# Reordered tail of the node pass and token stage of a graph and slice-attention kernel: token division moved forward, softmax division moved back

## What was changed

At the end of the main pass, VectorE handles the last tile's (d's) degree, mean and normalisation before it scales tile b's slice weights, and TensorE runs tile b's transposes before tile d's logits. The token division and the eight transposes of the divided tokens move into the main pass's block; `p_tok` is divided straight out of PSUM and the transposed tokens are copied by two engines. Eight `ident` matmuls (six before) stand ahead of the transposes and eight behind them. In the token stage the 12 and the 8 `keep` matmuls around the transposes go, the scale of the scores goes into the exponential, the softmax's division is done on the rows of `mix` with row sums from eight one-column matmuls, the copies of q/k/v, of `vw` and of `mix` are shared by two engines, and later `keep` counts change.

```diff
@@ -106,6 +106,7 @@
         ident = sb(whole, "ident", [P, P])
         ones = sb(whole, "ones", [P, P])
         tok = sb(whole, "tok", [P, 4, D])
+        tT = sb(whole, "tT", [P, DH, HG])
         wfx = sb(whole, "wfx", [P, DH, HG])
         mix = sb(whole, "mix", [P, 4, D])
         with ExitStack() as graph:
...
@@ -610,6 +611,7 @@
     tot = sb(scope, "s_tot", [P, 2, H])
     inv = sb(scope, "s_inv", [P, 2, H])
     sw = sb(scope, "s_sw", [P, HG])
+    den = sb(scope, "s_den", [P, 2, 4])
 
     one_idx = sb(scope, "g_idx", [P, 1], U32)
     row_idx = sb(scope, "g_row_idx", [P, 1], U32)
@@ -685,6 +687,9 @@
     fx_in = sem("s_fx_in")
     fx_ok = sem("s_fx_ok")
     tok_ok = sem("s_tok_ok")
+    tokT_ps = sem("s_tokT_ps")
+    tT_ok = sem("s_tT_ok")
+    turned_tok = p_tok[:, :, :].rearrange("p (h a) d -> p h (a d)", h=DH)
 
 
     S_HT, S_HTC, S_OWN, S_OWNADD = 10 - CPT, 11 - CPT, 15 - CPT, 16 - CPT
@@ -1234,6 +1239,8 @@
                 copy_swT(act, *divmod(d, TPT))
             with act.Else():
                 general_act(act)
+            act.wait_ge(tokT_ps, 1)
+            nc.scalar.activation(tT[:, 1, :], turned_tok[:, 1, :], ACT.Copy).then_inc(tT_ok, 1)
 
         @block.vector
         def _(dve):
@@ -1312,17 +1319,25 @@
                 steps(b, S_MIN)
                 steps(c, S_XN)
                 steps(d, S_OWNADD)
-                steps(b, S_INV, S_SW)
+                steps(b, S_INV)
                 steps(d, S_DEG, S_XS, S_STATS, S_AGGR)
                 steps(c, S_MIN)
-                steps(d, S_XN, S_MIN)
+                steps(d, S_XN)
+                steps(b, S_SW)
                 steps(c, S_INV, S_SW)
-                steps(d, S_INV, S_REAL, S_SW)
+                steps(d, S_MIN, S_INV, S_REAL, S_SW)
             with dve.Else():
                 general_dve(dve)
             dve.wait_ge(tok_ps, TILES)
-            nc.vector.tensor_copy(tok[:, :, :], p_tok[:, :, :]).then_inc(tok_ok, 1)
+            nc.vector.tensor_scalar(den[:, 0, :], p_tok[:, :, D - 1], 1e-5, None, ALU.add).then_inc(tok_ok, 1)
             dve.wait_ge(tok_ok, 1)
+            nc.vector.reciprocal(den[:, 1, :], den[:, 0, :]).then_inc(tok_ok, 1)
+            dve.wait_ge(tok_ok, 2)
+            nc.vector.tensor_tensor(tok[:, :, :], p_tok[:, :, :], den[:, 1, :].rearrange("p (j a) -> p j a", a=1).to_broadcast((P, 4, D)),
+                                    ALU.mult).then_inc(tok_ok, 1)
+            dve.wait_ge(tokT_ps, 1)
+            nc.vector.tensor_copy(tT[:, 0, :], turned_tok[:, 0, :]).then_inc(tT_ok, 1)
+            dve.wait_ge(tT_ok, 2)
 
         @block.tensor
         def _(pe):
@@ -1401,29 +1416,34 @@
                 steps(c, S_LG)
                 steps(a, S_TOK)
                 steps(d, S_XT)
-                steps(b, S_TOK)
+                steps(b, S_TOK, S_SWT)
                 steps(d, S_LG)
-                steps(b, S_SWT)
                 steps(c, S_TOK, S_SWT)
                 steps(d, S_TOK, S_SWT)
             with pe.Else():
                 general_pe(pe)
-            for _ in range(6):
+            for _ in range(8):
                 nc.tensor.matmul(p_x[:, 0:P], ident[:, :], ident[:, :], start=True, stop=True)
 
-
-def token_stage(nc, scope, sb, ps, sem, wfx, w_q, w_k, w_v, w_out, ident, tok, mix,
+            pe.wait_ge(tok_ok, 3)
+            for j in range(4):
+                for h in range(DH):
+                    e = nc.tensor.transpose(turned_tok[:, h, j * P:(j + 1) * P], tok[:, j, h * P:(h + 1) * P], ident[:, :])
+            e.then_inc(tokT_ps, 1)
+            for _ in range(8):
+                nc.tensor.matmul(p_x[:, 0:P], ident[:, :], ident[:, :], start=True, stop=True)
+
+
+def token_stage(nc, scope, sb, ps, sem, wfx, w_q, w_k, w_v, w_out, ident, ones, tT, mix,
                 b_out, mid, bo, bo_in, sl, sl_in):
 
     wqkv = sb(scope, "t_wqkv", [C, 3, C])
     wo = sb(scope, "t_wo", [C, H, D])
-    den = sb(scope, "t_den", [P, 2, 4])
-    tn = sb(scope, "t_tn", [P, 4, D])
-    tT = sb(scope, "t_tT", [P, DH, HG])
     tokT = sb(scope, "t_tokT", [C, HG])
     qkv = sb(scope, "t_qkv", [C, 3, HG])
     sc = sb(scope, "t_sc", [G, H, G])
-    sm = sb(scope, "t_sm", [G, 3, H])
+    most = sb(scope, "t_most", [G, H])
+    share = sb(scope, "t_share", [P, 4])
     aT = sb(scope, "t_aT", [G, H, G])
     vw = sb(scope, "t_vw", [G, H, D])
     p_a = ps(scope, "tp_a", [P, 2, 512])
@@ -1431,12 +1451,30 @@
     p_c = ps(scope, "tp_c", [P, 512])
     p_vw = ps(scope, "tp_vw", [P, 4, 512])
     w_in = sem("t_w_in")
-    mm = sem("t_products")
-    el = sem("t_elementwise")
+    tokT_ps = sem("t_tokT_ps")
+    tokT_ok = sem("t_tokT_ok")
+    qkv_ps = sem("t_qkv_ps")
+    q_ok = sem("t_q_ok")
+    k_ok = sem("t_k_ok")
+    v_ok = sem("t_v_ok")
+    sc_ps = sem("t_sc_ps")
+    most_ok = sem("t_most_ok")
+    sc_ok = sem("t_sc_ok")
     exped = sem("t_exped")
+    aT_ps = sem("t_aT_ps")
+    aT_ok = sem("t_aT_ok")
+    vw_ps = sem("t_vw_ps")
+    vw_ok = sem("t_vw_ok")
+    sum_ps = sem("t_sum_ps")
+    share_ok = sem("t_share_ok")
+    mix_ps = sem("t_mix_ps")
+    mix_ok = sem("t_mix_ok")
 
     def per_head(a):
         return a.rearrange("p (h a) -> p h a", a=1).to_broadcast((G, H, G))
+
+    def scores():
+        return p_c[0:G, :].rearrange("p (h k) -> p h k", h=H)
 
     with nc.Block() as block:
         @block.sync
@@ -1450,45 +1488,42 @@
 
         @block.vector
         def _(dve):
-
-            nc.vector.tensor_scalar(den[:, 0, :], tok[:, :, D - 1], 1e-5, None, ALU.add).then_inc(el, 1)
-            dve.wait_ge(el, 1)
-            nc.vector.reciprocal(den[:, 1, :], den[:, 0, :]).then_inc(el, 1)
-            dve.wait_ge(el, 2)
-            nc.vector.tensor_tensor(tn[:, :, 0:D], tok[:, :, :], den[:, 1, :].rearrange("p (j a) -> p j a", a=1).to_broadcast((P, 4, D)),
-                                    ALU.mult).then_inc(el, 1)
-            dve.wait_ge(mm, 1)
-            nc.vector.tensor_copy(tT[:, :, :], p_a[:, :, :]).then_inc(el, 1)
-            dve.wait_ge(mm, 2)
-            nc.vector.tensor_copy(tokT[:, :], p_c[0:C, :]).then_inc(el, 1)
-            dve.wait_ge(mm, 3)
-            nc.vector.tensor_copy(qkv[:, 0:2, :], p_a[0:C, :, :])
-            nc.vector.tensor_copy(qkv[:, 2, :], p_b[0:C, :]).then_inc(el, 1)
-
-            dve.wait_ge(mm, 4)
-            nc.vector.tensor_scalar(sc[:, :, :], p_c[0:G, :].rearrange("p (h k) -> p h k", h=H), C ** -0.5, None, ALU.mult).then_inc(el, 1)
-            dve.wait_ge(el, 7)
-            nc.vector.reduce_max(sm[:, 0, :], sc[:, :, :], AX_X).then_inc(el, 1)
-            dve.wait_ge(el, 8)
-            nc.vector.tensor_tensor(sc[:, :, :], sc[:, :, :], per_head(sm[:, 0, :]), ALU.subtract).then_inc(el, 1)
-            dve.wait_ge(exped, 1)
-            nc.vector.reduce_sum(sm[:, 1, :], sc[:, :, :], AX_X).then_inc(el, 1)
-            dve.wait_ge(el, 10)
-            nc.vector.reciprocal(sm[:, 2, :], sm[:, 1, :]).then_inc(el, 1)
-            dve.wait_ge(el, 11)
-            nc.vector.tensor_tensor(sc[:, :, :], sc[:, :, :], per_head(sm[:, 2, :]), ALU.mult).then_inc(el, 1)
-            dve.wait_ge(mm, 5)
-            nc.vector.tensor_copy(vw[:, :, :], p_vw[0:G, :, :].rearrange("p a (b d) -> p (a b) d", d=D)).then_inc(el, 1)
-            dve.wait_ge(mm, 6)
-            nc.vector.tensor_copy(aT[:, :, :], p_a[0:G, 0, :].rearrange("p (h g) -> p h g", h=H)).then_inc(el, 1)
-            dve.wait_ge(mm, 7)
-            nc.vector.tensor_copy(mix[:, :, :], p_vw[:, 0:2, :].rearrange("p a (b d) -> p (a b) d", d=D)).then_inc(el, 1)
-            dve.wait_ge(el, 15)
+            dve.wait_ge(tokT_ps, 1)
+            nc.vector.tensor_copy(tokT[:, :], p_c[0:C, :]).then_inc(tokT_ok, 1)
+            dve.wait_ge(qkv_ps, 1)
+            nc.vector.tensor_copy(qkv[:, 0, :], p_a[0:C, 0, :]).then_inc(q_ok, 1)
+
+            dve.wait_ge(sc_ps, 1)
+            nc.vector.reduce_max(most[:, :], scores(), AX_X).then_inc(most_ok, 1)
+            dve.wait_ge(most_ok, 1)
+            nc.vector.tensor_tensor(sc[:, :, :], scores(), per_head(most[:, :]), ALU.subtract).then_inc(sc_ok, 1)
+            dve.wait_ge(aT_ps, 1)
+            nc.vector.tensor_copy(aT[:, :, :], p_a[0:G, 0, :].rearrange("p (h g) -> p h g", h=H)).then_inc(aT_ok, 1)
+            dve.wait_ge(vw_ps, 1)
+            nc.vector.tensor_copy(vw[:, 4:8, :], p_vw[0:G, 2:4, :].rearrange("p a (b d) -> p (a b) d", d=D)).then_inc(vw_ok, 1)
+            dve.wait_ge(sum_ps, 1)
+            nc.vector.reciprocal(share[:, :], p_b[:, 0:4]).then_inc(share_ok, 1)
+            dve.wait_ge(share_ok, 1)
+            dve.wait_ge(mix_ps, 1)
+            nc.vector.tensor_tensor(mix[:, 0:2, :], p_vw[:, 0, :].rearrange("p (b d) -> p b d", d=D),
+                                    share[:, 0:2].rearrange("p (j a) -> p j a", a=1).to_broadcast((P, 2, D)), ALU.mult).then_inc(mix_ok, 1)
+            dve.wait_ge(mix_ok, 2)
 
         @block.scalar
         def _(act):
-            act.wait_ge(el, 9)
```

(63 more changed lines are left out.)

## What the kernel has to compute

```python
x = x + gnn(layernorm(x), weight, sl_w, sl_b, edges, edge_type)   # 212,500 edges, 8 relations
h = layernorm(x)
fx, xm = h @ W_fx + b_fx, h @ W_x + b_x                           # 8 heads of 64
sw = softmax((xm @ W_slice + b_slice) / temp)                     # per head: node x 64 slices
token = einsum(fx, sw) / (sw.sum(nodes) + 1e-5)                   # 64 slices x 64, per head
q, k, v = token @ W_q, token @ W_k, token @ W_v
attn = softmax(q @ k.T * 64 ** -0.5)
out = einsum(attn @ v, sw) @ W_out + b_out
x = x + out
```

## Where the time went without the edit

| | |
|---|---|
| time, median of 3 | 2481.69 us (2479.55 to 2484.1) |
| the profiled execution: time / span | 2481.9 us / 2479.8 us |
| PE busy | 2258.5 us (91%) |
| DVE / ACT / POOL busy | 1334.3 / 684.2 / 1671.1 us |
| last tiles without gathers, up to the token stage's first instruction | 2239 to 2281.8 us |
| token stage | 2281.8 to 2307.5 us |
| output pass | 2307.5 to 2477.5 us |

### Profiler output for the unedited kernel

One profiled execution on the slowest core, in us unless ns is written; L12 is line 12 of the kernel. 1 busy time (PEld: TensorE's weight loads), 2 busy tenths in 40 slices (PEclk: granted clock), 3 DMA queues, 4 the chain that ended last, 5 costly groups with the idle time before them and its releaser, 6 DMA issues. The chain is left out here.

```text
span 2479.8 us, 50370 instructions
## 1 busy us (share of the span) xinstructions
PE 2258.5 (91%) x13280; PEld 1955.5 (79%) x13280; DVE 1334.3 (54%) x4774; ACT 684.2 (28%) x2396; POOL 1671.1 (67%) x1797
## 2 busy tenths in 40 slices
PE   1578999999999999999999999999999999998999
PEld 0367888888888888888888888888888888886888
DVE  6645555655555555555555555555555655552322
ACT  6502332322323332232323323222323332212000
POOL 0077777777777777777777777777777777770550
PEclk9979999999999999999999999999999999999999
DMA  8643444444444444444444444444444444442992
GB/s 274 222 141 115 137 137 137 137 137 137 130 137 136 137 137 137 138 137 132 134 137 138 136 137 136 137 138 132 133 137 138 138 136 137 136 130 75 358 365 77
DMA packets 166731, 370.77 MB, mean 150 GB/s; under 512 B 38072, under 2 KB 83655, under 8 KB 166408
## 3 DMA queue, kind: packets, MB, share of 16 engines
q0 software_dynamic: 79968, 218.47, 30.8%
q1 hardware_dynamic: 72328, 135.72, 15.8%
q10 hardware_dynamic: 14112, 12.85, 1.5%
HBM read 302.67 MB, written 64.23 MB: 148 GB/s over the span
## 5 line engine op out<-in xcount | busy, mean ns | idle before, releaser
L1174 POOL DMA_INDIRECT a_rows<-table,a_idx x1649 | 1579.5, 958 | 502.3 <-issue 418.9
L1347 PEld LDWEIGHTS ap_chunk<-a_spot,a_rows 128*128 128x128 f32 x6664 | 877.8, 194 | 247.2 <-issue 107.6
L1347 PE MATMUL ap_chunk<-a_spot,a_rows 128*128 128x96 f32 x6664 | 912.2, 278 | 132.1 <-DMA a_rows<-table,a_idx 98.6
L1271 DVE TENSOR_TENSOR acc<-acc,ap_chunk 128x192 f32 x1666 | 584.8, 351 | 798.2 <-PE ap_chunk L1347 681.5
L1363 PE MATMUL ap_acc<-w_sb,acc 128*128 128x257 f32 x3136 | 762.9, 386 | 0.0
L1363 PEld LDWEIGHTS ap_acc<-w_sb,acc 128*128 128x128 f32 x3136 | 569.5, 192 | 67.0
L1252 DVE TENSOR_SCALAR a_spot<-a_count,keys 128x96 f32<-128x96 f32 x1666 | 346.1, 282 | 2.2 <-issue 1.6
L820 ACT ACTIVATE s_ex<-sp_lg,s_least 128x64 f32<-128x64 f32 x776 | 231.1, 324 | 346.5 <-DVE s_least L776 346.5
L804 ACT ACTIVATE s_xT<-sp_x 128x256 f32<-128x256 f32 x98 | 37.6, 383 | 721.3 <-PE sp_x L864 721.3
L886 PE MATMUL sp_tok<-s_xn,s_sw 128*128 128x256 f32 x784 | 190.9, 387 | 2.1 <-DVE s_sw L792 2.1
L1200 ACT ACTIVATE acc<-acc 128x2048 f32<-128x2048 f32 x91 | 173.9, 1912 | 38.1 <-DVE s_deg L747 35.6
(11 more groups left out here) (167 smaller groups left out, 1145.1 us busy)
## 6 DMA issues: line engine op xcount, KB each, us to landing
mid<-s_sx SPq DMA_DIRECT2D x98, 384.0 KB, 2.9
o_sl<-mid SPq DMA_DIRECT2D x98, 384.0 KB, 14.2
a_rows<-table,a_idx POOLq DMA_INDIRECT x1666, 2.8
p_x<-in_x SPq DMA_DIRECT2D x14, 896.0 KB, 7.3
table<-p_hn SPq DMA_DIRECT2D x14, 896.0 KB, 6.3
s_bs<-in_x SPq DMA_DIRECT2D x98, 128.0 KB, 3.4
s_hrow<-table SPq DMA_DIRECT2D x98, 128.0 KB, 4.1
out<-o_ot ACTq DMA_DIRECT2D x98, 128.0 KB, 5.3
```

What stands on the lines that cost most here:

```text
L1174: pool.indirect_dma_start(out=rows[:, c, :], out_offset=None, in_=table, in_offset=bass.IndirectOffsetOnAxis(ap=idx[:, k, c:c + 1], axis=0 ...
L1271: nc.vector.tensor_tensor(a, a, part.rearrange("p (a l) -> p a l", l=LOC), ALU.add).then_inc(added, 1)
L1347: e = nc.tensor.matmul(p_chunk[:, pair % BANKS, at:at + KEYS], rows[:, c, h * P:(h + 1) * P], spot[:, c, :], start=True, stop=True)
```

## A guess before measuring

Bound: a TensorE chain with hand-overs, about 45 us between last gathers and output pass, whose losses the kernel loses. Gains 1.6 + 1.2 less 0.8 for the clock make 2 us, so 2479.6 us; range 2475.5 to 2482.5 us.

## On the chip

The edit hardly moved the run time (+0.28%).

| | before | changed |
|---|---|---|
| median of 20 | 2480.55 us | 2487.85 us |
| lowest to highest | 2476.54 to 2484.41 | 2479.68 to 2492.74 |
| profiled execution: time / span | 2481.9 / 2479.8 us | 2486.06 / 2484.2 us |
| ratio, 95% interval | | 1.0028 [1.0022, 1.0035] |

The change makes the kernel slower by 0.28%, about 7 us. The output pass is the same in both traces, 169.47 us of TensorE. The two traced executions differ by 3.9 us before TensorE reaches the changed part at all: an identical block of 24 message passes starts at 2249.62 before and at 2245.70 in the changed kernel. So stages of two kernels are compared by their distance from that block and not from the span's start.

The account below looks back on a forecast made before the run.

Parts of the forecast that it names:

- The tail of the last tiles: End of main pass: new order saves about 3.6 us, thicker padding eats it, token stage starts near 2281.6 as before.
- The weights: Token stage: q/k/v products wait for all four loads, starting near 2288.8, not 2290.39; 1.6 us gained, some 4 us wait.
- The shared copies and the thinner padding: Token stage behind the q/k/v products: shorter padding and shared copies give about 1.2 us.
- The clock: At the new wait before q/k/v: about even odds that the granted clock falls, costing some 1.5 us.
- The case named for the other side: Token stage: clock falls in the new wait and again around the softmax, shared copies are given back; ends at 2483 us.

## Looking back

### Why the prediction was wrong

The main cause: in the changed kernel TensorE waits 4.04 us, idle, for the token stage's weights; behind that wait its granted clock falls from 2.4 to 1.2 GHz, and it stays there to the end of the stage, with 25 us in which the engine is busy without a gap. That costs 12.9 us. Filling the same wait with padding (matmuls nobody reads), and changing nothing else, took the kernel from 2487.85 to 2475.9 us; the q/k/v products started as late, and the rest of the stage took 15.63 us instead of 28.51.

Point by point:

- The tail of the last tiles. Forecast: the new order saves about 3.6 us, thicker padding before the barrier takes it back, and the token stage starts as before. Counted from the same block of matmuls, the last tile's token product starts 4.3 us sooner (20.46 us after the block, 24.78 before) and the stage 1.6 us sooner (30.59 after 32.17). The sum was 1.6 us too cautious. The forecast did not see that the new order opens a wait of 2.52 us ahead of the last tile's token product, behind which the clock fell for a moment (its 8 passes took 2.88 us, 1.99 before), nor that TensorE's own idle time ahead of the padding would shrink, from 2.05 us to 0.17 us.
- The weights. Forecast: the stage's first products can start 5.7 us earlier, but the four loads are issued no sooner, and the last lands 5.3 us after its issue, so q/k/v gain only 1.6 us and a wait of some 4 us arises. Measured: 5.3 us to landing, a wait of 4.04 us, q/k/v 7.17 us into the stage instead of 8.60, a gain of 1.4 us. This step held.
- The shared copies and the thinner padding. Forecast 1.2 us; at the full clock the part from q/k/v to the output pass took 15.63 us against 17.17, a gain of 1.5 us. This step held.
- The clock. This is the step that failed. The prediction saw that the clock might fall behind the new wait, gave it even odds and a cost of "some 1.5 us", beside one pair of passes that had taken 0.66 us behind 3.70 us of idle time. That is the size of the one fall in this stretch of the trace before, shown under this list: the group behind that pair took 3.20 us where 1.89 is usual, and the next one 1.88 us, at full speed. So the price took for granted that the clock comes back within some 3 us. The prediction carried 0.8 us into the sum; the term measured 12.9 us, because the clock did not come back. With 12.9 in place of 0.8 the forecast of 2479.6 us becomes 2491.7 us, or 2490.1 with the stage's earlier start (1.6 us): near the 2487.85 us measured, and on the right side. In the traces, stage start 1.6, q/k/v 1.4 and shorter rest 1.5 us gained and 12.9 us lost make 8.3 us more, against 7.3 us between the medians. The case named for the other side was a clock that falls in the wait and again in the thinner padding, at 2483 us. It named the right wait, but it was one fall that lasted, the padding that decided stands right behind the q/k/v products and not around the softmax, and the price was too small again.

The last tiles in the trace before; the first row stands ahead of the 3.70 us of idle time, the others behind it:

```profile
2258.51 1.89 PE L886 MATMUL sp_tok<-s_xn,s_sw 128*128 128x256 f32 x8
...
2264.55 3.20 PE L886 MATMUL sp_tok<-s_xn,s_sw 128*128 128x256 f32 x8
2267.58 1.88 PE L879 MATMUL ap_acc<-wxs,s_xT 128*128 128x512 f32 x4
```

Why one fall lasts 3 us and another 25: what TensorE does right behind the wait matters, and the padding there had been thinned by the same change. With 16 padding passes behind the q/k/v products, as before, instead of 10, the wait unchanged, the kernel took 2481.15 us, and the trace shows the clock back ahead of the scores. With that padding left thin and the later padding restored it took 2492.04 us. The return is partly luck: behind the same wait and the same 10 passes the clock was back at the scores in the one traced execution of that last kernel, and not in that of the changed kernel. The thin padding by itself does no harm: with the weights loaded ahead of time there was no wait, the clock stayed at 2.4 GHz through it, and the kernel took 2472.81 us.

The Trainium skill, page "TensorE: Matmul & The Clock Gate", section "HAM oscillation — how this bites in real kernels", describes matmul bursts between DMA waits of about 3 to 5 us, each wait followed by a start at the lower clock. On the fall the traces agree: each of the four traced executions with a wait of 4.0 to 4.2 us for the weights showed it, and the one with 0.47 us did not. Here a shorter wait was enough as well: behind the 2.52 us ahead of the last tile's token product the clock fell in six of seven traces. The same page, section "What's actually happening", says that the activity window is free-running, so that the same kernel can meet the transition at different points from run to run; that fits the same passes behind the same wait ending at either clock here, though no run shows the window itself.

What stays open: whether it is the number of passes behind the products or their density that decides about the return. The two were not varied apart, nor was the shape of the products, and how often the clock returns is judged by the times of the executions, since only one of each kernel was traced. A smaller edit was not tried either: the q/k/v products wait for `W_out` (512 KB), which they do not read, while their own three weights of 16 KB had landed within 0.2 us of TensorE falling idle. `W_out` is first read behind the scores, 5.0 us after the q/k/v products start when the clock is full, and it landed 4 us after TensorE fell idle. So by an estimate from these numbers a wait of its own there would have been over when TensorE reached it.

### What to carry to other kernels

Work moved ahead of a stage does not help beyond the load that the stage waits for, and the wait it opens can cost three times its own length by the clock: 4 us idle, 12.9 us lost. Price a fall of the clock by the whole stage behind it at half speed, not by the mildest fall in the trace. Move the loads together with the work (15.0 us better than the change as made), or fill the wait (12.0 us better), and thin padding out only where no wait stands ahead of it. Before either, look whether the first product behind a wait reads everything that the wait counts.

### What the runs showed of the hardware

- A TensorE whose matmul records leave no gap can stay at half clock: 25.00 us busy of 25.00, granted clock 0.50, through products of 64 rows and, between them, 128 x 128 padding in groups of 4 to 14 passes, with weight loads busy for 16.82 us. Where the old kernel had only the order of the last tiles' steps changed, the clock fell behind 3.58 us of idle time and was back after some 5 us of unbroken 128 x 128 passes.
- The return can hang on six passes (10 or 16 behind the q/k/v products), and not in every execution: medians 2487.85 and 2481.15 us, or 7.3 us above and 0.4 us below the old kernel timed beside each.
- A 512 KB load on SyncE's queue took 5.3 us from issue to landing in both kernels, with TensorE busy meanwhile before and idle for 4.04 us of it in the changed one.
- An idle 2.52 us ahead of the last tile's token product was followed by the lower clock in six of seven traces (2.88 to 3.64 us for its 8 passes) and not in the seventh, that of the kernel with the weights loaded early (2.00 us). In all six the clock was back by the padding's second group of passes (16 in 1.95 us, or the 12 passes in 1.50 us where the old kernel had only the order changed).
